# Squared norms on one Trainium2 core: transposes and a VectorE sum in place of matmuls with a selector

### What is the reference?

```python
y = einsum('nchw,dc->ndhw', gn(x), Wp) + bp          # 256 channels -> 8 heads x (32 point + 32 value)
# each of 8 heads x 2 x 2 regions: 64x64 pixels, 64 centres (8x8 block means)
nx = x_point / maximum(norm(x_point, axis=2), 1e-12) # over the 32 point channels of one head
nc = c_point / maximum(norm(c_point, axis=2), 1e-12)
sim = sigmoid(alpha * einsum('mlc,msc->mls', nx, nc) + beta)
max_v, max_i = sim.max(axis=2), sim.argmax(axis=2)   # one centre for each pixel
agg = (centre values + sum of max_v * values of its pixels) / (1 + sum of max_v)
disp = max_v * agg[max_i]
x = x + einsum('nchw,dc->ndhw', disp, Wm) + bm       # layer 0
x = x + gn(x) * gate                                 # layer 1, one factor for each channel
```

### What was edited?

For each of two pixel tiles and two channel blocks, TensorE no longer multiplies the 128x128 tile of squares by a selector of four columns (two passes in fp32, so eight weight loads and eight matmuls a step), but transposes the tile into 128 columns of the bank: four transposes fill the whole bank with pixels on partitions and channels along the free axis. VectorE then sums each run of 32 channels into a new buffer, 16 sums for each partition, and takes the maximum with the guard from there. The other engines' programs are the same.

```diff
+        norm2 = sb("norm2", [P, TILES * HEADS])
...
+        s_n2s = sem("norms_summed")
...
                 if on(G1):
                     dve.wait_ge(s_n2, upto(G1))
-                    V.tensor_scalar(rnorm[:, :], n_ps[:, 0:TILES * HEADS], NORM2_MIN, None, ALU.max).then_inc(s_nc, 1)
+                    V.tensor_reduce(norm2[:, :], n_ps[:, :].rearrange("p (a c) -> p a c", c=CH), axis=AX.X,
+                                    op=ALU.add).then_inc(s_n2s, 1)
+                    dve.wait_ge(s_n2s, upto(G1))
+                    V.tensor_scalar(rnorm[:, :], norm2[:, :], NORM2_MIN, None, ALU.max).then_inc(s_nc, 1)
...
                     for t in range(TILES):
                         for m in range(M):
-                            c = HEADS * t + HPM * m
-                            op = mm(n_ps[:, c:c + HPM], ysq[:, m, t * P:(t + 1) * P], hsum[:, :, 0], start=True,
-                                    stop=True)
+                            c = (t * M + m) * P
+                            op = nc.tensor.transpose(n_ps[:, c:c + P], ysq[:, m, t * P:(t + 1) * P], ident[:, :])
                     op.then_inc(s_n2, 1)
```

### Where does the old version spend its time?

The page is one execution under the profiler, slowest core; times in us unless marked ns, Lnnn a source line. Parts: engine busy times, 40 slices in busy tenths (PEclk is TensorE's granted clock), DMA queues, the critical chain, the costliest instruction groups (busy, mean ns, idle before and its releaser), DMA issues.

```text
span 4747.4 us, 141619 instructions
## 1 busy us (share of the span) xinstructions
PE 4436.3 (93%) x51792; PEld 4259.2 (90%) x51792; DVE 3599.6 (76%) x7894; ACT 3326.7 (70%) x8843; POOL 3219.1 (68%) x3519
## 2 busy tenths in 40 slices
PE   2888999999999999999999999999999999999992
PEld 2788999999999999999999999999999999999982
DVE  5766778887887878887788878887788777777763
ACT  5766677777777777777777767777777776666652
POOL 2555666676777777777777767777777777777762
PEclk8999999999999999999999999999999999999996
DMA  5544455586877778777777767777678776666668
GB/s 182 126 100 110 113 121 129 136 189 165 186 189 186 181 169 189 184 189 178 174 189 181 190 164 182 190 186 187 162 187 191 186 167 145 155 150 156 155 153 261
DMA packets 1823073, 798.83 MB, mean 168 GB/s; under 512 B 1629216, under 2 KB 1629616, under 8 KB 1822384
## 3 DMA queue, kind: packets, MB, share of 16 engines
q1 hardware_dynamic: 1822384, 789.77, 68.7%
HBM read 395.15 MB, written 260.05 MB: 138 GB/s over the span
## 4 chain that ended last, share of the span: by engine, by line
PE 70%; POOL 13%; issue 6%; POOLq 4%; ACT 3%; DMA 2%; SPq 1%; DVE 1%; ACTq 0%; DVEq 0%
PE bank L1136 48%; PE bank L1302 8%; PE bank L1244 6%; PE bank L1289 4%; POOL xl L722 3%; PE bank L1275 3%; POOL vals L729 2%; POOL dl L736 2%; POOL vpart L676 2%; POOL fin L682 2%; DMA out<-fin 1%; DMA chunk<-x 1%; ACT xh L874 1%; ACT ysq L865 1%; POOLq L579 0%
## 5 line engine op out<-in xcount | busy, mean ns | idle before, releaser
L722 POOL TENSOR_TENSOR xl<-xr,xh 128x512 fp32r<-128x512 f32 x512 | 654.7, 1279 | 584.4 <-ACT xh L874 569.9
L729 POOL TENSOR_TENSOR vals<-vals,vpart 128x528 f32<-128x528 f32 x512 | 614.8, 1201 | 519.2 <-ACT vpart L915 519.1
L1036 DVE TENSOR_TENSOR gath<-bank,mv 128x512 f32<-128x512 f32 x503 | 347.9, 692 | 622.9 <-PE bank L1244 622.0
L1021 DVE TENSOR_REDUCE rank<-bank 128x8 f32<-128x512 f32 x1024 | 694.8, 690 | 94.4 <-PE bank L1136 81.5
L849 ACT ACTIVATE yh<-bank,bpf 128x256 fp32r<-128x256 f32 x1024 | 428.4, 469 | 364.6 <-PE bank L1136 363.7
L1136 PE MATMUL bank<-xh,wph 128*128 128x256 f32 x2048 | 583.8, 285 | 92.7 <-POOL xl L722 58.8
L1046 DVE TENSOR_TENSOR hot<-bank,rank 128x512 bf16<-128x512 f32 x1024 | 655.6, 682 | 0.0
L676 POOL TENSOR_TENSOR vpart<-vals,vpart 128x528 bf16<-128x528 f32 x512 | 611.6, 1194 | 64.6 <-ACT vpart L843 64.5
L736 POOL TENSOR_TENSOR dl<-dsq,dh 128x512 fp32r<-128x512 f32 x503 | 649.6, 1291 | 6.6 <-ACT dsq L917 6.4
L889 ACT ACTIVATE dh<-bank 128x512 fp32r<-128x512 f32 x503 | 299.8, 596 | 481.8 <-PE bank L1275 481.5
L1136 PE MATMUL bank<-ch,yh 128*128 128x256 f32 x2048 | 620.9, 303 | 0.0
(11 more groups left out here) (204 smaller groups left out, 13241.6 us busy)
## 6 DMA issues: line engine op xcount, KB each, us to landing
xr<-x SPq DMA_DIRECT2D x1024, 128.0 KB, 2.5
mixed<-xr SPq DMA_DIRECT2D x480, 256.0 KB, 2.6
chunk<-x SPq DMA_DIRECT2D x448, 256.0 KB, 3.9
fin<-mixed SPq DMA_DIRECT2D x448, 256.0 KB, 3.8
out<-fin SPq DMA_DIRECT2D x896, 128.0 KB, 3.4
xr<-x SPq DMA_DIRECT2D x64, 256.0 KB, 6.6
hot_t<-hot SPq DMA_TRANSPOSE x1024, 2.5
out<-hot_t SPq DMA_DIRECT2D x18, 512.0 KB, 6.0
```

What stands on the lines that cost most here:

```text
L722: pool.tensor_tensor(xl[:, G0 % 2], xr[:, G0 % SLOTS], xh[:, G0 % 2].bitcast(F32), ALU.subtract).then_inc(s_xl, 1)
L729: pool.tensor_tensor(vals[:, G2 % 2], vals[:, G2 % 2], vpart[:, 0], ALU.subtract).then_inc(s_r1, 1)
L1021: op = V.tensor_reduce(rank[:, t], sims[t], axis=AX.X, op=ALU.max)
L1036: V.tensor_tensor(g_out.rearrange("p (a c) -> p a c", c=CH) if J1 >= late and J1 % 2 else gath[:, :].rearrange("p (a c) -> p a c", c=CH), ...
```

### How fast was the old version?

| what | before |
|---|---|
| time, median of 3 runs | 4761.88 us (4758.69 to 4763.6) |
| span of the profiled execution | 4747.4 us |
| TensorE matmul busy | 4436.3 us (93%) |
| TensorE weight load busy | 4259.2 us (90%) |
| VectorE busy | 3599.6 us (76%) |
| ScalarE busy | 3326.7 us (70%) |
| GpSimd busy | 3219.1 us (68%) |
| TensorE's share of the chain that ended last | 70% |

### What was expected?

TensorE was taken to bound the kernel at 8.62 us a step; three quarters of 0.45 us a step, over some 480 steps, gave a 162 us gain and a forecast of 4600 us, range 4540 to 4700 us.

### Did it help?

The kernel now needs 1.6% more time.

The changed kernel takes 4832.4 us (median of 4 runs, 4830.88 to 4837.67) against 4760.28 us for the kernel before (median of 4 runs): a ratio of 1.0161, 95% interval 1.0147 to 1.0176. It is slower by 1.6%, and the time lies outside the forecast range. The span of the profiled execution is 4835.8 us.

A forecast was written before the change was run, and what follows sets the result against it.

The forecast's parts named there:

- TensorE bounds the kernel, and the norms are on its path: From 1700 to 2200 us TensorE is busy for 493.19 of 500 us; the norms are its last work of a step.
- Four transposes give TensorE back 0.45 us a step, at most 230 us: On TensorE, eight passes of 1.05 us a step give way to four transposes of 0.60 us.
- The sum takes 0.69 us and mostly fits into VectorE's idle time before the gather product: VectorE's added 128x512 reduction from PSUM takes 690 ns; VectorE idles 1.24 us a step in front of the gather products.
- the forecast was 162: Predicted net gain in us: three quarters of TensorE's 0.45 us a step, in some 480 steps.
- nothing is left of the 1.15 us between guard and projection: The sum's 0.69 and TensorE's 0.45 us use up this slack, so VectorE often holds TensorE a few tenths.
- the guard keeps its 0.17 us: Between norms and next projection, the guard's 0.17 us from the kernel before was the only price given for it.
- The strongest way to the other side: Only 0.5 of the sum's 0.69 us finds idle time; VectorE sets 8.8 us steps, 4855 us; chance of slower 0.08.

### Why was the prediction wrong?

**The main cause of the slower kernel is the guard's new source.** The guard is the small maximum behind the sum, which the next projection waits for. Summing into SBUF turned it from PSUM-to-SBUF into SBUF-to-SBUF, and in that form it waits until the instruction that GpSimd is executing ends: 425 of 512 guards began while GpSimd was busy, they took a median of 0.78 us and ended 0.03 us behind GpSimd, and the others took 0.17 to 0.18 us. With the sums left in PSUM, and no other buffer moved, the guard took 0.175 us and the kernel 4674.8 us instead of 4832.4, that is 157.6 us less. With the guard as a reduction over pairs in SBUF it took 0.187 us and the kernel 4640.7 us. So neither reading from SBUF nor waiting for the sum is slow, but this operation from SBUF to SBUF beside a busy GpSimd. Both kernels with a quick guard lie in the forecast range of 4540 to 4700 us.

The Trainium skill, SBUF — State Buffer, section Who interferes with whom, states that `tensor_scalar` can take a port pair that VectorE shares with GpSimd, that whoever issues first holds it for the whole instruction, and that `tensor_reduce` on trn2 never contends. The trace agrees: ends 0.03 us apart for the one, 0.187 us throughout for the other, also for the 434 reductions that began beside a busy GpSimd. The Trainium skill, VectorE: DVE Perf Modes, section What auto-detection actually checks, has the fast mode with two ports taken if a single source and the destination are in SBUF and their outermost dimensions are both even or equal. No run here shows the mode itself, only that the source and the operation decide.

**A second cause is an address.** The new 64-byte buffer was declared in front of the weights and centres. An unused buffer of that size at the same place, in the kernel before, raised the time by 66 us (ratio 1.0140, 1.0123 to 1.0157), with 119 to 120 instead of 114 to 115 ns from one three-pass matmul to the next in three kinds of four. In the changed kernel the shift costs 30 us, since TensorE waits for the guard anyway: with the buffer declared last it took 4802.4 us.

**Point by point.**

- TensorE bounds the kernel, and the norms are on its path: right. With the transposes alone, on the shifted addresses, the kernel took 4638.9 us, against 4822.4 us for the selector matmuls on the same addresses: 184 us less.
- Four transposes give TensorE back 0.45 us a step, at most 230 us: right in kind and size. From the first norm instruction to the first similarity, the median went from 0.91 to 0.41 us.
- The sum takes 0.69 us and mostly fits into VectorE's idle time before the gather product: right. It takes 0.678 us, and adding it to the transposes, sums kept in PSUM, raised the time by 36 us. Transposes and sum together are worth 4822.4 - 4674.8 = 148 us on equal addresses; the forecast was 162.
- Less the sum's 0.69 us and TensorE's gain of 0.45 us, nothing is left of the 1.15 us between guard and projection: nearly right in its result, but not in its terms, as the norms move earlier together with the projection. On equal addresses the median from the guard's end to the projection's start was 1.17 us with the selector, 1.01 us with the transposes (0.16 us less and not 0.45) and 0.28 us with the sum in PSUM. Where the projection starts at once behind the guard, it is 0.15 us.
- **The step that failed: the guard keeps its 0.17 us.** It was left at the price of before, without asking where it now reads, and it took 0.653 us on average. With next to no slack left, 157.6 of the 246 us by which it grew in 512 steps went into the kernel's time. On the kernel before, where the slack was there, the same slow guard (0.767 us, behind a copy to SBUF) left TensorE's wait for it at 35.6 us against 32.9, and the kernel lost about 31 us beyond the shift of the addresses.
- The strongest way to the other side, VectorE setting a step of 8.8 us: the side was right and the time nearly (4855 us forecast for it, 4832 measured), by luck, since the reason was not. VectorE set no such step: it was busy for 446.89 of the 500 us from 1700 to 2200. Not the sum's length but the guard's wait held TensorE up, and with both the sum and a quick guard the kernel is faster than before.
- The shift of the addresses was in no term of the sum.

One change at a time, on equal (shifted) addresses, the kernel took 4822 us with the shift alone, 4639 with the transposes, 4675 with the sum, and 4832 with the guard from SBUF. Of the 232 us between the forecast of 4600 and the measured time, the guard is thus 158. The other 75 would be mostly the shift, if it costs there what it cost the kernel before; no run has a quick guard on the old addresses.

### What carries over to other kernels?

When an operand of a small VectorE instruction moves from PSUM to SBUF, ask what GpSimd is executing at that moment: a 16-element maximum went from 0.17 to 0.65 us on average and cost 158 us. Keep such a link in PSUM, or use an operation that was seen not to wait, as the reduction here. And declare a new buffer behind the existing ones when two kernels are compared, because 64 unused bytes in front of the weights slowed this kernel by 1.4%.

### What did the hardware show that was not expected?

TensorE's rate depended on addresses. In the unchanged program, an unused buffer that shifts the weights and centres, and every other buffer behind it, by 64 bytes against the split inputs took three kinds of matmul (similarities, projection, value projection) from 114 or 115 to 119 or 120 ns a matmul of 256 columns, and the kernel from 4756.1 to 4822.4 us, at the same granted clock of 1.00 between 1700 and 2200 us. The output projection, whose two operands lie behind the new buffer and shift together, had 120 ns in every run. By the declared sizes, with 8 bytes of padding behind one buffer, `xh` and `wph` are 81,856 bytes apart before and 81,920 (640 x 128) with the shift, while `dh` and `wmh` are 20,480 (160 x 128) apart in both; that a distance of a multiple of 128 bytes between weights and moving data is what slows TensorE would fit, but was only argued. A shift by 128 bytes, in the run with the guard as a reduction, gave 114.5 ns for the value projection, but 116.1 for the projection and 117.7 for the similarities, so the rule is not that simple, and it stays open.
